# The last two head pairs' output projection written straight as token rows, in the hand-over from attention to the second feed-forward

## The chip, the cores and the metric

The kernel runs on the 8 cores of one Trainium2 chip. Each core takes one sequence of 512 tokens and holds all the weights; the cores don't exchange anything. The metric is the device time in microseconds of the slowest core, as the median of several executions.

## The reference

A block of three residual stages on x of 512 tokens by 128 features. LN is a layer norm without weights.

```python
x = x + 0.5 * ffn(LN(x))          # sum over 8 experts: (silu(x @ Wg) * (x @ Wu)) @ Wd, 128 -> 512 -> 128
x = x + attn(LN(x))               # below
x = x + 0.5 * ffn(LN(x))
# attn: 16 heads, q and k of 2 x 64 features, v of 64
P = softmax(Q1 @ K1.T / 8) - lam * softmax(Q2 @ K2.T / 8)
Y = concat_heads(P @ V) @ Wo + bo
attn = ((Y - mean) * rsqrt(var + 1e-5) * gamma + beta) * 0.2
```

## The kernel before

**Numbers.** Most products are made as three fp32r matmuls: each operand is split into a high part (a rounded copy, made by ScalarE) and a low part (the rest, made by VectorE or GpSimd), and high x high, low x high and high x low are added in PSUM (`three_pass`, L32). Transposes are matmuls with the identity in transpose mode; the value matmuls (probabilities times V) are true fp32.

**Order.** Each engine has its own program, written out by hand, and engines meet only at semaphores. So an instruction stands behind everything that its engine's program has ahead of it. Attention is a loop over 64 slots, one for a head and a tile of 128 queries (`ORDER`, L255). Slot i has scores on TensorE, `maximum` on VectorE, two exponentials on ScalarE (`exps`, L733), reciprocals and scaling, a mix of the two softmaxes (GpSimd, for every fourth slot VectorE, `mix` L560), four transposes (`transpose_p`, L906), and a copy out of PSUM (`copy_p`, ScalarE L742 or VectorE L565). After each 8 slots the two heads' values are weighed into psO (`weigh_v`, L916), split to `o_hi` (L748) and `o_lo` (L571), and projected onto psY (`project_o`, L947), which sums all pairs as [features, tokens]. There is one o_hi and one o_lo, so `high_o(g)` waits for the projection of pair g-1 (`wo_done`).

**The end of attention.** Pair 7 is done in two halves of 256 tokens. Its slots are ordered so that half 0 comes first. TensorE's steps 64 to 70 do in turn: the transposes of slots 60 to 63 (into banks of psA, free by then), `project_o(6)`, `weigh_last(0)`, `weigh_last(1)` (L927), `project_last(0)` (L940) onto psY, `turn_back(0)` (L865: two transposes make token rows of ScalarE's copy `turn_T`, L779), `project_last(1)`, `turn_back(1)`. ScalarE makes o_hi of a half (L776) and then turn_T with the bias bo; VectorE makes o_lo of both halves (L577) ahead of everything that follows.

**The norms.** VectorE then takes the statistics of y (L467, L471, L474), GpSimd makes rstd by a power (L395), VectorE scales y (L590), makes the new x_a (L598), takes the statistics of x_a, makes z (L479). TensorE turns z (`transpose_z`, L805), ScalarE makes z_hi (L690), VectorE z_lo (L484), and the second feed-forward begins, with gate and up matmuls of 512 tokens (L829). `NORMS` (L164) is the order of the norms, which GpSimd's program follows. Before the transposes of z TensorE runs turns of the identity (`keep_clock`, L800; `IDLE_TURNS`, L192): 45 ahead of half 0, 2 between, 7 ahead of the feed-forward. ScalarE loads the table of Silu with a small activation at the end of attention (L780).

Of the kernel before, what the change touches and what calls it, by code (L numbers as in the profile page):

```python
# [19 lines left out]
P = 128  # L20
# [46 lines left out]
def program(nc, m, ctx, X, Wq, bq, Wk, bk, Wv, bv, Wo, bo, gamma, beta, lam, Wg, Wu, Wd, out):  # L67
# [58 lines left out]
    o_hi, o_lo = m.sb("o_hi", [P, S], F32R), m.sb("o_lo", [P, S], F32R)  # L126
# [10 lines left out]
    psH = [psM[:, 0:HS], psO[:, 0:HS]]  # L137
    tiles = [slice(half * HALF, (half + 1) * HALF) for half in range(HALVES)]
# [22 lines left out]
    y_T_done, y_turned, y_scaled, residual_done, x2_done = (  # L161
        m.sem(n) for n in ("y_T_done", "y_turned", "y_scaled", "residual_done", "x2_done"))

    NORMS = [("z", 0, 0), ("z", 0, 1), ("z", 1, 0), ("z", 1, 1), ("y", 0, 0), ("y", 0, 1), ("z", 2, 0), ("z", 2, 1)]  # L164
# [27 lines left out]
    IDLE_TURNS = [(26, 4, 4), (22, 3, 7), (45, 2, 7)]  # L192
# [65 lines left out]
    TURNED_LAST, COPIED_LAST = SLOTS + 1, SLOTS + 2  # L258
    HALF_AT = (COPIED_LAST, COPIED_LAST + 1)
    LAST_O_HIGH, LAST_PROJECT, LAST_Y, LAST_TURN = 1, 2, 3, 3  # L260
    SPARE_T = SLOTS - HALF_SLOTS
    ATTN_STEPS = HALF_AT[1] + LAST_TURN + 1
    DVE_STEPS = COPIED_LAST + 1
# [7 lines left out]
    def turned_at(i):  # L271

        return [s for s in range(SLOTS) if min(s + TURN, TURNED_LAST) == i]

    def copied_at(i):

        return [s for s in range(SLOTS) if min(s + COPY, COPIED_LAST) == i]
# [14 lines left out]
    def half_due(i, lag):  # L292
        return HALF_AT.index(i - lag) if i - lag in HALF_AT else None

    SCALED_V, SCALED_LESS, MIXED_V = (0, 2), (2,), (3,)
    COPIED_V = (SLOTS - 3, SLOTS - 1)
# [91 lines left out]
    def _(pool):  # L390
# [61 lines left out]
        for norm in NORMS[4:]:  # L452
            norm_scale(norm)
# [4 lines left out]
    def _(dve):  # L458
# [58 lines left out]

        def feed_forward(f, x_from, x_to):
            for c in range(NC + 1):
                if c < NC:  # L520
                    hidden(NC * f + c)
                if f == 0 and c == 0:
                    low_first(2)
                if c >= 1:
                    low_h(NC * f + c - 1)
                if f == 0 and c == TAKE_ROWS:
                    small_biases()
                if f == 0 and c - 1 in A_STEP and A_STEP[c - 1][0] == "q":
                    split_q(A_PIECES.index(A_STEP[c - 1]), A_STEP[c - 1])
            for half in range(HALVES):  # L530
                at = tiles[half]
                dve.wait_ge(dT_back, HALVES * f + half + 1)
                nc.vector.scalar_tensor_tensor(x_to[:, at], psH[half].rearrange("p (j e) -> p j e", e=E), FFN_SCALE, x_from[:, at],
                                               ALU.mult, ALU.add).then_inc(x_done, 1)
# [36 lines left out]
        def low_o(g):  # L571
            dve.wait_ge(o_hi_done, g + 1)
            nc.vector.scalar_tensor_tensor(o_lo[:], psO[:], bv_s[:, g:g + 1], f32(o_hi[:]), ALU.add, ALU.subtract).then_inc(o_lo_done, 1)  # L573

        def low_last_o(half):
            dve.wait_ge(o_hi_done, LAST + half + 1)
            nc.vector.scalar_tensor_tensor(o_lo[:, cols[half]], psH[half], bv_s[:, LAST:LAST + 1], f32(o_hi[:, cols[half]]), ALU.add, ALU.subtract).then_inc(o_lo_done, 1)  # L577

        def turned_y(j):
            half, n = divmod(j, HALF)  # L580
            return psH[half][:, n * P:(n + 1) * P]
# [19 lines left out]
        def attention():  # L601
# [4 lines left out]
            for i in range(DVE_STEPS):  # L606
                if i < SLOTS:
                    maximum(i)
# [4 lines left out]
                past = SLOTS - 1 if i == SLOTS else slot_due(i, MIX_V)  # L613
                if past is not None and mixed_by_vector(past) and (past < SLOTS - 1 or i == SLOTS):
                    mix(past)
# [8 lines left out]
                for past in copied_at(i):  # L624
                    if copied_by_vector(past):
                        copy_p(past)
# [22 lines left out]
            for half in range(HALVES):  # L649
                low_z(2, half)  # L650
# [17 lines left out]
        attention()  # L668
        feed_forward(1, x_a, x_b)
# [3 lines left out]
    def _(act):  # L673
# [27 lines left out]

        def feed_forward(f):
# [12 lines left out]
            act.wait_ge(d_done, NC * (f + 1))  # L715
            for half in range(HALVES):
                nc.scalar.activation(turn_T[:, cols[half]], psD[:, cols[half]], ACT.Copy).then_inc(dT_copied, 1)
            if f == 0:
                split_high(NE, 2)
# [28 lines left out]
        def high_o(g):  # L748
            wait(act, wo_done, g)
            act.wait_ge(pv_done, g + 1)  # L750
            nc.scalar.activation(o_hi[:], psO[:], ACT.Identity, bias=bv_s[:, g:g + 1]).then_inc(o_hi_done, 1)

        def attention():
# [3 lines left out]
            for i in range(ATTN_STEPS):  # L757
                if i == COPY:
                    act.wait_ge(a_lo_done, len(A_PIECES))
                for past in copied_at(i):  # L760
                    if not copied_by_vector(past):
                        copy_p(past)
# [6 lines left out]
                if i < SLOTS:  # L769
# [22 lines left out]
        attention()  # L792
        for half in range(HALVES):
# [5 lines left out]
    def _(pe):  # L799
        def keep_clock(turns):  # L800

            for _ in range(turns):
                nc.tensor.matmul(psT[:, 0], ident[:], ident[:], start=True, stop=True, is_transpose=True)  # L803

        def transpose_z(n):  # L805
            if n == 1:
                pe.wait_ge(bias_done, 7)
            for half in range(HALVES):
                keep_clock(IDLE_TURNS[n][half])
                for j in range(HALF):  # L810
                    pe.wait_ge(z_done, J * n + half * HALF + j + 1)
                    last = nc.tensor.matmul(psH[half][:, j * P:(j + 1) * P], z[:, half * HALF + j], ident[:], start=True, stop=True,
                                            is_transpose=True)
                last.then_inc(zT_done, 1)
# [29 lines left out]
        def feed_forward(f, n):  # L844
            keep_clock(IDLE_TURNS[n][HALVES])
# [94 lines left out]
        def project_last(half):  # L940
            if half == 1:
                pe.wait_ge(y_T_done, 1)
            pe.wait_ge(o_lo_done, LAST + half + 1)
            three_pass(nc, psY[:, cols[half]], wo_hi[:, LAST], wo_lo[:, LAST], o_hi[:, cols[half]], o_lo[:, cols[half]],
                       False, True, same_group=half == 1).then_inc(wo_done, 1)

        def project_o(g):  # L947
            pe.wait_ge(o_lo_done, g + 1)
            three_pass(nc, psY[:], wo_hi[:, g], wo_lo[:, g], o_hi[:], o_lo[:], g == 0, g == PAIRS - 1).then_inc(wo_done, 1)

        def attention():
# [6 lines left out]
            for i in range(ATTN_STEPS):  # L958
# [25 lines left out]
        transpose_z(2)  # L984
# [28 lines left out]
```

## Time and profile before

| | us |
|---|---|
| median of 3 runs | 335.43 |
| lowest and highest run | 335.09, 349.78 |
| the profiled execution | 335.48 |
| its span on the slowest core (core 4) | 333.3 |
| spans of the 8 cores | 332.0 to 333.3 |

The span runs from the first to the last instruction of a core; the time of an execution holds 2.2 us more around it. Times in rows are counted from the start of core 4's span. In a timeline row, the first number is the start, the second the duration of the group (all in us), then the engine, the line of the kernel, the operation, output and inputs with their shapes, and the count; in brackets how long the engine was idle before it, and who released it. PE is TensorE, PEld its weight loads, DVE VectorE, ACT ScalarE, POOL GpSimd. A true fp32 matmul shows as two records (the value line L922 has 112 for 56 matmuls).

### The profile page before, as it was taken

The page shows a single profiled execution, that of the slowest core. Times are in us where ns is not written, and L with a number is a line of the kernel's source. Part 1 is how long each engine was busy: PE and PEld are TensorE (multiplying, and loading weights), DVE is VectorE, ACT ScalarE, POOL GpSimd, SP SyncE. Part 2 cuts the span into 40 slices and gives each one's busy share as a digit, 9 for nine tenths or more (in the row PEclk, how much of TensorE's full clock was granted, in tenths as well). Part 3 has the DMA queues.
Part 4 walks back from the last instruction along what each step waited for, and adds up shares of the span by engine and source line. Part 5 has one row for each costly group of instructions (what it writes and reads, how often), then busy time and mean ns, then how long its engine had stood idle before and what let it go on. Part 6 is the DMA issues. An engine that isn't in the chain of part 4 may idle for free.

```text
span 333.3 us, 5208 instructions; the slowest of 8 cores (332.0 to 333.3 us)
## 1 busy us (share of the span) xinstructions
PE 319.3 (96%) x1652; PEld 216.0 (65%) x1652; DVE 262.1 (79%) x496; ACT 259.1 (78%) x566; POOL 218.8 (66%) x203
## 2 busy tenths in 40 slices
PE   8999999999898999999999999999898999999996
PEld 8688788887455554555554555554467788888884
DVE  3876789886889898899988888988896676666663
ACT  2878888884689987999989899898854377777762
POOL 2535677993199796999998898879952135555510
PEclk9999999999999999999999999999999999999999
DMA  6486756430000030000300000000000003332000
GB/s 158 154 219 126 213 141 156 115 94 3 0 2 2 0 94 3 0 0 2 84 15 0 0 2 1 3 0 0 2 0 4 0 0 84 104 95 96 3 0 31
DMA packets 21532, 16.73 MB, mean 50 GB/s; under 512 B 3289, under 2 KB 17410, under 8 KB 21506
## 3 DMA queue, kind: packets, MB, share of 16 engines
q1 hardware_dynamic: 21506, 16.41, 18.5%
q8 instruction: 13, 0.21, 0.3%
q14 instruction: 13, 0.11, 0.1%
HBM read 16.14 MB, written 0.26 MB: 49 GB/s over the span
## 4 chain that ended last, share of the span: by engine, by line
PE 82%; DVE 11%; ACT 3%; POOL 1%; issue 1%; DVEq 0%; POOLq 0%; ACTq 0%
PE psA L896 13%; PE psA L35 9%; PE psO L922 8%; PE psA L36 8%; PE psA L39 8%; PE psT L913 8%; PE psY L35 5%; PE psY L39 5%; PE psY L36 5%; DVE neg_max L550 3%; PE psM L35 3%; PE psT L803 2%; DVE e L557 2%; PE psM L39 2%; PE psM L36 2%; DVE k_lo L540 1%
## 5 line engine op out<-in xcount | busy, mean ns | idle before, releaser
L550 DVE TENSOR_REDUCE neg_max<-psA 128x1 f32<-128x512 f32 x128 | 82.0, 682 | 10.5 <-PE psA L896 10.0
L739 ACT ACTIVATE e<-psA,neg_max 128x512 f32<-128x512 f32 x128 | 87.2, 695 | 3.1 <-DVE neg_max L550 2.5
L512 DVE TENSOR_TENSOR e<-psA,e 128x512 f32<-128x512 f32 x64 | 44.2, 691 | 36.1 <-ACT e L695 26.4
L430 POOL TENSOR_TENSOR e<-e 128x512 f32<-128x512 f32 x48 | 63.2, 1316 | 5.6
L695 ACT ACTIVATE e<-psA 128x512 f32<-128x512 f32 x64 | 38.3, 599 | 24.6 <-PE psA L39 22.7
L424 POOL TENSOR_SCALAR e<-e,recips 128x512 f32<-128x512 f32 x48 | 42.2, 879 | 18.6 <-DVE recips L554 18.5
L746 ACT ACTIVATE room<-psT 128x512 f32<-128x512 f32 x60 | 36.6, 610 | 9.2 <-PE psT L913 9.0
L402 POOL TENSOR_TENSOR wd_lo<-raw_d,wd_hi 128x512 fp32r<-128x512 f32 x15 | 20.9, 1394 | 31.9 <-ACT wd_hi L680 31.9
L913 PE MATMUL psT<-ident,e 128*128 128x128 f32 x240 | 39.3, 286 | 0.1
L913 PEld LDWEIGHTS psT<-ident,e 128*128 128x128 f32 x240 | 25.2, 140 | 21.9 <-issue 20.1
L402 POOL TENSOR_TENSOR wg_lo<-raw_g,wg_hi 128x512 fp32r<-128x512 f32 x15 | 21.9, 1460 | 20.7 <-ACT wg_hi L680 20.7
L896 PEld LDWEIGHTS psA<-k_hi,q_hi 64*128 64x128 f32 x128 | 11.9, 183 | 34.2 <-issue 17.8
L896 PE MATMUL psA<-k_hi,q_hi 64*128 64x512 f32 x128 | 32.0, 496 | 0.3 <-ACT e L739 0.3
L922 PE MATMUL psO<-room,v_sb 128*64 128x512 f32 x112 | 29.8, 616 | 1.3 <-DVE o_lo L573 1.3
L426 POOL TENSOR_SCALAR e<-e,recips,minus_lam 128x512 f32<-128x512 f32 x39 | 30.5, 782 | 0.2
L739 ACT ACTIVATION_READ_ACCUMULATOR e<-psA,neg_max 128x1 f32 x128 | 27.3, 213 | 0.0
L402 POOL TENSOR_TENSOR wu_lo<-raw_u,wu_hi 128x512 fp32r<-128x512 f32 x15 | 22.9, 1527 | 4.7 <-ACT wu_hi L680 4.7
L896 PE MATMUL psA<-k_hi,q_lo 64*128 64x512 f32 x128 | 25.5, 392 | 0.0
L896 PE MATMUL psA<-k_lo,q_hi 64*128 64x512 f32 x128 | 25.4, 391 | 0.0
L35 PE MATMUL psA<-z_hi,wg_hi 128*128 128x512 f32 x63 | 25.0, 397 | 0.2 <-POOL wu_lo L402 0.2
L36 PE MATMUL psA<-z_hi,wg_lo 128*128 128x512 f32 x63 | 25.0, 396 | 0.0
L35 PE MATMUL psA<-z_hi,wu_hi 128*128 128x512 f32 x63 | 24.8, 394 | 0.0
(178 smaller groups left out, 724.1 us busy)
## 6 DMA issues: line engine op xcount, KB each, us to landing
raw_g<-in_L_ffn_Wg_dram SPq DMA_DIRECT2D x16, 256.0 KB, 3.1
raw_u<-in_L_ffn_Wu_dram SPq DMA_DIRECT2D x16, 256.0 KB, 3.7
raw_d<-in_L_ffn_Wd_dram SPq DMA_DIRECT2D x16, 256.0 KB, 4.8
room<-in_L_attn_Wq_dram SPq DMA_DIRECT2D x4, 256.0 KB, 7.7
room<-in_L_attn_Wk_dram SPq DMA_DIRECT2D x4, 256.0 KB, 7.0
room<-in_L_attn_Wv_dram SPq DMA_DIRECT2D x2, 256.0 KB, 5.9
room<-in_L_attn_Wo_dram SPq DMA_DIRECT2D x2, 256.0 KB, 5.8
x_a<-in_L_attn_X_dram SPq DMA_DIRECT2D x2, 128.0 KB, 2.5
```

The lines of the kernel that those rows point to most:

```text
L35: nc.tensor.matmul(out, w_hi, m_hi, start=start, stop=False, skip_group_check=same_group)
L36: nc.tensor.matmul(out, w_lo, m_hi, start=False, stop=False, skip_group_check=same_group)
L39: return nc.tensor.matmul(out, w_hi, m_lo, start=False, stop=stop, skip_group_check=same_group)
L402: nc.gpsimd.tensor_tensor(w_lo[k][:, u % RING], raw[k][:, u % RING], f32(w_hi[k][:, u % RING]), ALU.subtract).then_inc(w_split, 1)
L424: nc.gpsimd.tensor_scalar(e1[:, i % E1], e1[:, i % E1], r1, 1.0, ALU.mult, ALU.mult).then_inc(e1_scaled, 1)
L430: nc.gpsimd.tensor_tensor(e1[:, i % E1], e1[:, i % E1], e2[:, i % E2], ALU.add).then_inc(probs_pool, 1)
L512: nc.vector.tensor_tensor(hid[:, g % 2], psU[g % 2], gate[:, g % 2], ALU.mult).then_inc(hid_done, 1)
L550: nc.vector.tensor_reduce(neg_max[:, i % E1, n:n + 1], psA[i % 2][:, n], axis=AX_X, op=ALU.max, negate=True).then_inc(max_done, 1)
L739: nc.scalar.activation(e, psA[i % 2][:, n], ACT.Exp, bias=neg_max[:, i % E1, n:n + 1], accum_out=sums[:, i % E1, n:n + 1]).then_inc(exp_do ...
L896: last = nc.tensor.matmul(psA[i % 2][:, softmax], q[rows, n, at], k[rows, n], start=step == 0, stop=step == 2)
L913: last = nc.tensor.matmul(bank_t(i)[:, kt], e1[:, i % E1, kt * P:(kt + 1) * P], ident[:], start=True, stop=True, is_transpose=True)
L922: last = nc.tensor.matmul(psO[head * D:(head + 1) * D], v_sb[:, kt, h], probs_kq[:, h % HB, kt], start=(kt == 0), stop=(kt == J - 1))
```

## The change

Only the end of attention is rewritten; a few constants with it.

- o_hi and o_lo get two buffers (`OB = 2`). `high_o(g)` waits for the projection of pair g-2.
- psY now sums pairs 0 to 5 only. ScalarE copies it to `turn_T` with the bias, all 512 tokens in one activation, ahead of its last copies of probabilities.
- `turn_rows(half)` brings two tiles of turn_T as token rows into a row sum psR (psY for half 0, psT for half 1), by a matmul with the identity that isn't in transpose mode, so that later matmuls can add to it.
- `project_rows(g, half)` adds pairs 6 and 7: for each tile of 128 tokens the o slice is the stationary side and Wo's 128 columns are the moving side, three matmuls per tile. The rows of y are then read by VectorE where they are; `project_o(6)`, `project_last`, the ScalarE copies of halves and `turn_back` of attention are gone.
- Order on TensorE: transposes of slots 60 to 63, `weigh_last(0)`, rows of half 0, `weigh_last(1)`, rows of half 1, transposes of z half 0, 6 turns of the identity, transposes of z half 1. The 45, 2 and 7 turns are gone.
- Order on ScalarE: turn_T, copies of slots 59 and 60, the table load for Silu, copy of 62, o_hi of half 0, copy of 63, o_hi of half 1.
- Order on VectorE: reciprocals of slot 63, o_lo of pair 6, the mix of slot 63, copy of slot 61, the residual, o_lo of half 0, the output of half 0 complete, o_lo of half 1, statistics of x_a half 0, statistics of y half 1, z of half 0, scale of y half 1, z_lo of half 0, output of half 1, statistics, z and z_lo of half 1.

```diff
     psH = [psM[:, 0:HS], psO[:, 0:HS]]
+    psR = [psY[:, 0:HS].rearrange("p (j e) -> p j e", e=E), psT[:]]
+    psR = [rows[:, 0:HALF] for rows in psR]
     tiles = [slice(half * HALF, (half + 1) * HALF) for half in range(HALVES)]
     cols = [slice(half * HS, (half + 1) * HS) for half in range(HALVES)]
...
-    NORMS = [("z", 0, 0), ("z", 0, 1), ("z", 1, 0), ("z", 1, 1), ("y", 0, 0), ("y", 0, 1), ("z", 2, 0), ("z", 2, 1)]
+    y_T_done, rows_done, y_scaled, residual_done, x2_done = (
+        m.sem(n) for n in ("y_T_done", "rows_done", "y_scaled", "residual_done", "x2_done"))
+
+    NORMS = [("z", 0, 0), ("z", 0, 1), ("z", 1, 0), ("z", 1, 1), ("y", 0, 0), ("z", 2, 0), ("y", 0, 1), ("z", 2, 1)]
...
-    IDLE_TURNS = [(26, 4, 4), (22, 3, 7), (45, 2, 7)]
+    IDLE_TURNS = [(26, 4, 4), (22, 3, 7)]
+    END_TURNS = (6, 6)
...
-    COPIED_V = (SLOTS - 3, SLOTS - 1)
+    COPIED_V = (SLOTS - 3,)
...
 
         def output_stats(half):
-            dve.wait_ge(y_turned, half + 1)
+            dve.wait_ge(rows_done, half + 1)
             norm_stats(("y", 0, half), turned_y)
 
         def scale_output(half):
...
+
+        def attention_end():
+            reciprocals(SLOTS - 1)
+            low_o(LAST - 1)
+            mix(SLOTS - 1)
+            copy_p(SLOTS - 3)
             nc.vector.scalar_tensor_tensor(x_a[:], beta_b[:].to_broadcast([P, J, E]), ATTN_SCALE, x_b[:],
                                            ALU.mult, ALU.add).then_inc(residual_done, 1)
             low_last_o(0)
-            low_last_o(1)
             dve.wait_ge(residual_done, 1)
             output_stats(0)
             scale_output(0)
-            output_stats(1)
             output(0)
+            low_last_o(1)
             dve.wait_ge(x2_done, 1)
             norm_stats(("z", 2, 0), lambda j: x_a[:, j])
+            output_stats(1)
+            norm_z(("z", 2, 0), lambda j: x_a[:, j])
             scale_output(1)
+            low_z(2, 0)
             output(1)
             dve.wait_ge(x2_done, 2)
             norm_stats(("z", 2, 1), lambda j: x_a[:, j])
-            for half in range(HALVES):
-                norm_z(("z", 2, half), lambda j: x_a[:, j])
-            for half in range(HALVES):
-                low_z(2, half)
+            norm_z(("z", 2, 1), lambda j: x_a[:, j])
+            low_z(2, 1)
 
         def first_norms(n, x):
...
-            wait(act, wo_done, g)
+            wait(act, wo_done, g - OB + 1)
             act.wait_ge(pv_done, g + 1)
-            nc.scalar.activation(o_hi[:], psO[:], ACT.Identity, bias=bv_s[:, g:g + 1]).then_inc(o_hi_done, 1)
+            nc.scalar.activation(o_hi[:, g % OB], psO[:], ACT.Identity, bias=bv_s[:, g:g + 1]).then_inc(o_hi_done, 1)
+
+        def high_last_o(half):
+            act.wait_ge(wo_done, LAST - OB + 1)
+            act.wait_ge(pv_done, LAST + half + 1)
+            nc.scalar.activation(o_hi[:, LAST % OB, cols[half]], psH[half], ACT.Identity, bias=bv_s[:, LAST:LAST + 1]).then_inc(o_hi_done, 1)
...
-                if i < SLOTS:
-                    exps(i)
+                exps(i)
                 if (g := pair_due(i, O_HIGH)) is not None:
                     high_o(g)
-                if (half := half_due(i, LAST_O_HIGH)) is not None:
-                    act.wait_ge(wo_done, LAST)
-                    act.wait_ge(pv_done, LAST + half + 1)
-                    nc.scalar.activation(o_hi[:, cols[half]], psH[half], ACT.Identity, bias=bv_s[:, LAST:LAST + 1]).then_inc(o_hi_done, 1)
-                if (half := half_due(i, LAST_Y)) is not None:
-                    act.wait_ge(wo_done, LAST + half + 1)
-                    nc.scalar.activation(turn_T[:, cols[half]], psY[:, cols[half]], ACT.Identity, bias=bo_s[:]).then_inc(y_T_done, 1)
+
+        def attention_end():
+            act.wait_ge(wo_done, LAST - 1)
+            nc.scalar.activation(turn_T[:], psY[:], ACT.Identity, bias=bo_s[:]).then_inc(y_T_done, 1)
+            copy_p(SLOTS - COPY)
+            copy_p(SLOTS - COPY + 1)
             nc.scalar.activation(act_warm[:], ident[:, 0:1], ACT.Silu)
+            copy_p(SLOTS - 2)
+            high_last_o(0)
+            copy_p(SLOTS - 1)
+            high_last_o(1)
...
+                nc.tensor.matmul(room_, ident[:], ident[:], start=True, stop=True, is_transpose=True)
+
+        def transpose_half(n, half):
+            if n < 2:
+                keep_clock(IDLE_TURNS[n][half])
+            for j in range(HALF):
+                pe.wait_ge(z_done, J * n + half * HALF + j + 1)
+                last = nc.tensor.matmul(psH[half][:, j * P:(j + 1) * P], z[:, half * HALF + j], ident[:], start=True, stop=True,
+                                        is_transpose=True)
+            last.then_inc(zT_done, 1)
 
         def transpose_z(n):
             if n == 1:
                 pe.wait_ge(bias_done, 7)
             for half in range(HALVES):
...
-        def project_last(half):
-            if half == 1:
+        def turn_rows(half):
+            if half == 0:
                 pe.wait_ge(y_T_done, 1)
-            pe.wait_ge(o_lo_done, LAST + half + 1)
-            three_pass(nc, psY[:, cols[half]], wo_hi[:, LAST], wo_lo[:, LAST], o_hi[:, cols[half]], o_lo[:, cols[half]],
-                       False, True, same_group=half == 1).then_inc(wo_done, 1)
+            else:
+                wait_copied(SPARE_T)
+            for n in range(HALF):
+                at = half * HS + n * P
+                nc.tensor.matmul(psR[half][:, n], turn_T[:, at:at + P], ident[:], start=n == 0, stop=False, skip_group_check=True)
+
+        def project_rows(g, half):
+            pe.wait_ge(o_lo_done, g + (half + 1 if g == LAST else 1))
+            for n in range(HALF):
+                at = slice(half * HS + n * P, half * HS + (n + 1) * P)
+                hi, lo = o_hi[:, g % OB, at], o_lo[:, g % OB, at]
+                nc.tensor.matmul(psR[half][:, n], hi, wo_hi[:, g], start=False, stop=False, skip_group_check=True)
+                nc.tensor.matmul(psR[half][:, n], hi, wo_lo[:, g], start=False, stop=False, skip_group_check=True)
+                last = nc.tensor.matmul(psR[half][:, n], lo, wo_hi[:, g], start=False, stop=g == LAST, skip_group_check=True)
+            if g == LAST:
+                last.then_inc(rows_done, 1)
...
-                if i in HALF_AT:
-                    weigh_last(HALF_AT.index(i))
-                if (half := half_due(i, LAST_TURN)) is not None:
-                    pe.wait_ge(y_T_done, half + 1)
-                    turn_back(half).then_inc(y_turned, 1)
-                if (half := half_due(i, LAST_PROJECT)) is not None:
-                    project_last(half)
+
+        def attention_end():
+            transpose_p(SPARE_T)
+            transpose_p(SPARE_T + 1)
+            transpose_p(SPARE_T + 2)
+            transpose_p(SPARE_T + 3)
+            weigh_last(0)
+            turn_rows(0)
+            project_rows(LAST - 1, 0)
+            project_rows(LAST, 0)
+            weigh_last(1)
+            turn_rows(1)
+            project_rows(LAST - 1, 1)
+            project_rows(LAST, 1)
+            transpose_half(2, 0)
+            keep_clock(END_TURNS[0], psA[1][:, 1, 0:P])
+            transpose_half(2, 1)
 
```

The parts left out are the changed order in `NORMS`, which GpSimd follows, the removal of the helpers that placed the old steps 64 to 70 in the loops, renamed semaphores, and two functions taken out of `feed_forward` without a change to it.

## Rows read from the trace of the kernel before

**Rows 1.** The page, the chain that ended last, shares of the span by engine.

```profile
PE 82%; DVE 11%; ACT 3%; POOL 1%; issue 1%; DVEq 0%; POOLq 0%; ACTq 0%
```

**Rows 2.** The chain of waits in order of time: start us, us, what.

```profile
252.38 0.47 ACT o_hi L776
252.86 0.48 ACT turn_T L779
...
253.93 0.51 DVE bn L467 x2
...
262.66 0.23 PE psA L35
```

**Rows 3.** Timeline of TensorE from the last slots to the first gate matmul.

```profile
241.73 0.66 PE L913 MATMUL psT<-ident,e 128*128 128x128 f32 x4
...
242.31 1.94 PE L922 MATMUL psO<-room,v_sb 128*64 128x512 f32 x8
...
248.60 1.95 PE L936 MATMUL psM<-room,v_sb 128*64 128x256 f32 x16
...
250.38 1.90 PE L936 MATMUL psO<-room,v_sb 128*64 128x256 f32 x16
...
252.43 0.28 PE L36 MATMUL psY<-o_hi,wo_lo 128*128 128x256 f32 x1
...
252.54 0.28 PE L39 MATMUL psY<-o_lo,wo_hi 128*128 128x256 f32 x1
...
255.02 5.08 PE L803 MATMUL psT<-ident 128*128 128x128 f32 x45
...
262.42 0.48 PE L35 MATMUL psA<-z_hi,wg_hi 128*128 128x512 f32 x1
```

**Rows 4.** Timeline of VectorE, GpSimd and ScalarE around the last slot.

```profile
244.65 0.66 DVE L557 TENSOR_SCALAR e<-e,recips,minus_lam 128x512 f32<-128x512 f32 x1
...
245.12 1.32 POOL L430 TENSOR_TENSOR e<-e 128x512 f32<-128x512 f32 x1
245.18 0.69 ACT L751 ACTIVATE o_hi<-psO,bv_s 128x512 fp32r<-128x512 f32 x1 [0.77 <-PE psY L39]
...
245.35 1.64 DVE L562 SCALAR_TENSOR_TENSOR e<-e,recips 128x512 f32<-128x512 f32 x1
...
246.91 0.74 DVE L573 SCALAR_TENSOR_TENSOR o_lo<-psO,bv_s,o_hi 128x512 fp32r<-128x512 f32 x1
```

**Rows 5.** The mix's line over the whole run: duration ns min/median/max, first and last start.

```profile
L562 DVE SCALAR_TENSOR_TENSOR e<-e,recips x16: 724/732/1716, 102.0 to 245.3; 128x512 f32<-128x512 f32 x16
```

**Rows 6.** Timeline of ScalarE, VectorE and GpSimd from the last outputs to z_hi.

```profile
250.65 0.47 ACT L776 ACTIVATE o_hi<-psM,bv_s 128x256 fp32r<-128x256 f32 x1 [2.75 <-PE psM L936]
251.16 0.48 DVE L577 SCALAR_TENSOR_TENSOR o_lo<-psM,bv_s,o_hi 128x256 fp32r<-128x256 f32 x1 [1.71 <-ACT o_hi L776]
...
254.71 1.28 ACT L780 ACT_TABLE_LOAD   x1
...
254.82 0.60 DVE L590 SCALAR_TENSOR_TENSOR y<-psM,mv,gamma_b 128x128 f32<-128x128 f32 x2
...
255.06 0.70 POOL L395 TENSOR_TENSOR rstd<-var_eps,minus_half 128x2 f32<-128x2 f32 x1 [8.62 <-DVE var_eps L474]
255.34 0.49 DVE L467 BATCH_NORM_STATS2 bn<-psO 128x6 f32<-128x128 f32 x2
...
258.46 0.61 DVE L598 SCALAR_TENSOR_TENSOR x_a<-y,rstd,x_a 128x128 f32<-128x128 f32 x2
...
260.91 0.60 DVE L479 TENSOR_SCALAR z<-x_a,mv,rstd 128x128 f32<-128x128 f32 x2 [0.32 <-POOL rstd L395]
...
261.43 0.42 DVE L484 TENSOR_TENSOR z_lo<-psM,z_hi 128x256 fp32r<-128x256 f32 x1
...
261.94 0.38 ACT L690 ACTIVATE z_hi<-psO 128x256 fp32r<-128x256 f32 x1 [0.54 <-PE psO L812]
```

**Rows 7.** Windows: length, busy us of PE, PEld, DVE, ACT, POOL, PEclk, DMA, GB/s.

```profile
256.00:258.00 2.00, 2.00 (x21) 2.00 (x20) 1.86 (x11) 0.20 (x1) 0.81 (x2) 1.00 0.00 0
...
330.00:331.00 1.00, 0.53 (x4) 0.21 (x3) 0.71 (x2) 0.04 (x1) 0.00 (x0) 1.00 0.00 0
331.00:332.00 1.00, 0.00 (x0) 0.00 (x0) 0.04 (x1) 0.00 (x0) 0.00 (x0) 0.97 0.37 124
```

More of the change, by code:

```diff
@@ L125, in program @@
     raw_o = room[:, QK + V:QK + V + O].rearrange("p (g e) -> p g e", e=E)
-    o_hi, o_lo = m.sb("o_hi", [P, S], F32R), m.sb("o_lo", [P, S], F32R)
+    OB = 2
+    o_hi, o_lo = m.sb("o_hi", [P, OB, S], F32R), m.sb("o_lo", [P, OB, S], F32R)
     gate, hid = e1[:, 0:2], e1[:, 2:4]
@@ L271, in turned_at @@
     def turned_at(i):
-        return [s for s in range(SLOTS) if min(s + TURN, TURNED_LAST) == i]
+        return [i - TURN] if i >= TURN else []
     def copied_at(i):
-        return [s for s in range(SLOTS) if min(s + COPY, COPIED_LAST) == i]
+        return [i - COPY] if i >= COPY else []
     def pair_due(i, lags):
@@ L451, in _ @@
                 split_low(LATE_U, LATE_STEP[i])
-        for norm in NORMS[4:]:
+        for norm in (("y", 0, 0), ("z", 2, 0), ("y", 0, 1), ("z", 2, 1)):
             norm_scale(norm)
@@ L516, in low_h, with back_to_x @@
             nc.vector.tensor_tensor(h_lo[g % NH], hid[:, g % 2], f32(h_hi[g % NH]), ALU.subtract).then_inc(h_lo_done, 1)
+        def back_to_x(f, x_from, x_to):
+            for half in range(HALVES):
+                at = tiles[half]
+                dve.wait_ge(dT_back, HALVES * f + half + 1)
+                nc.vector.scalar_tensor_tensor(x_to[:, at], psH[half].rearrange("p (j e) -> p j e", e=E), FFN_SCALE, x_from[:, at],
+                                               ALU.mult, ALU.add).then_inc(x_done, 1)
         def feed_forward(f, x_from, x_to):
@@ L529, in feed_forward @@
                     split_q(A_PIECES.index(A_STEP[c - 1]), A_STEP[c - 1])
-            for half in range(HALVES):
[L531 to L534, printed above, removed]
+            back_to_x(f, x_from, x_to)
         def low_m(use, psM_=psM[:]):
@@ L605, in attention @@
                 low_m(use, bank)
-            for i in range(DVE_STEPS):
-                if i < SLOTS:
-                    maximum(i)
+            for i in range(SLOTS):
+                maximum(i)
                 if i == 0:
@@ L612, in attention @@
                     reciprocals(past)
-                past = SLOTS - 1 if i == SLOTS else slot_due(i, MIX_V)
-                if past is not None and mixed_by_vector(past) and (past < SLOTS - 1 or i == SLOTS):
+                past = slot_due(i, MIX_V)
+                if past is not None and mixed_by_vector(past):
                     mix(past)
@@ L700, in high_h, with turn_copies @@
             nc.scalar.activation(h_hi[g % NH], hid[:, g % 2], ACT.Copy).then_inc(h_hi_done, 1)
+        def turn_copies():
+            for half in range(HALVES):
+                nc.scalar.activation(turn_T[:, cols[half]], psD[:, cols[half]], ACT.Copy).then_inc(dT_copied, 1)
         def feed_forward(f):
@@ L715, in feed_forward @@
             act.wait_ge(d_done, NC * (f + 1))
-            for half in range(HALVES):
-                nc.scalar.activation(turn_T[:, cols[half]], psD[:, cols[half]], ACT.Copy).then_inc(dT_copied, 1)
+            turn_copies()
             if f == 0:
@@ L756, in attention @@
                 high_m(use, bank)
-            for i in range(ATTN_STEPS):
+            for i in range(SLOTS):
                 if i == COPY:
@@ L760, in attention @@
                 for past in copied_at(i):
-                    if not copied_by_vector(past):
-                        copy_p(past)
+                    copy_p(past)
                 if i - M_READ in M_AT:
@@ L799, in _, with keep_clock @@
     def _(pe):
-        def keep_clock(turns):
+        def keep_clock(turns, room_=psT[:, 0]):
             for _ in range(turns):
-                nc.tensor.matmul(psT[:, 0], ident[:], ident[:], start=True, stop=True, is_transpose=True)
+                nc.tensor.matmul(room_, ident[:], ident[:], start=True, stop=True, is_transpose=True)
[7 more added lines that the diff above has]
+            last.then_inc(zT_done, 1)
         def transpose_z(n):
@@ L808, in transpose_z @@
             for half in range(HALVES):
[L809 to L814, printed above, removed]
+                transpose_half(n, half)
         def first_gate_up():
@@ L938, in weigh_last @@
             last.then_inc(pv_done, 1)
[L940 to L941 removed]
+        def turn_rows(half):
+            if half == 0:
                 pe.wait_ge(y_T_done, 1)
[L943 to L945 removed]
+            else:
[13 more added lines that the diff above has]
+                last.then_inc(rows_done, 1)
         def project_o(g):
             pe.wait_ge(o_lo_done, g + 1)
[L949 removed]
+            three_pass(nc, psY[:], wo_hi[:, g], wo_lo[:, g], o_hi[:, g % OB], o_lo[:, g % OB], g == 0, g == LAST - 2).then_inc(wo_done, 1)
         def attention():
@@ L957, in attention @@
             score(0)
-            for i in range(ATTN_STEPS):
+            for i in range(SLOTS):
                 if i + 1 < SLOTS:
```

28 lines of the change are left out of this document (9 added, 19 removed).

## The prediction, made before the changed kernel was run

> **What bounds the kernel now.** I read the page first, for who holds the end: TensorE holds 82% of the chain that ended last and VectorE 11% [rows 1]. The change touches none of the long stages, only the hand-over from attention to the second feed-forward, so the question is which engine holds the end there. I read the chain of waits in order of time for that. It is on TensorE until about 252.4 us, goes over ScalarE and back, and from 253.93 us it is on VectorE almost without a break, until the second feed-forward's matmuls step at 0.23 us from 262.66 us [rows 2]. After that TensorE is the bound to the end, and a change that starts that stage earlier by some time ends the kernel earlier by as much. Everything is therefore counted to one event: the first gate matmul, 262.42 us before [rows 3]. The timeline of each engine gives the durations.
>
> The tail before is in three parts: TensorE's transposes, value matmuls and last projections (to 252.8 us), a first turn back (y of half 0 is read by VectorE from 253.93 us), and a VectorE chain of 8.5 us from there to the first gate matmul.
>
> **Part 1: the wait of the last-but-one output goes.** With two o buffers ScalarE no longer waits for the sixth projection. Its o_hi stood 0.77 us behind PE psY [rows 4]; it now starts right after the last exponential, near 244.42 us, and ends at 245.12. VectorE has ended the scaling of slot 63 at 244.65+0.66=245.31, takes o_lo (0.74) and starts the last mix at about 246.0 instead of 245.35. That looks like a delay of 0.66 us for the last transposed slot, but the mix took 1.64 us, while the same line takes 732 ns in its median [rows 4, 5]: it ran beside the GpSimd add that ended at 245.12+1.32=246.44. Before, 0.55 us of it lay behind that add. I let it end at 247.1 instead of 246.99 (bounds 246.75, if it were never slowed, and 247.65, if it keeps its whole 1.64). The four transposes of slot 63 follow at about 247.15, and the next instruction comes 0.58 us behind a group of four, as at 241.73 to 242.31 [rows 3]. The value matmuls of half 0 thus start at 247.75 instead of 248.60. What went from between is the seventh pair's three-pass projection, 0.9 us. **Gain 0.85 us** (0.3 to 1.2).
>
> ScalarE's new order costs nothing on the path: turn_T (0.7), two copies (0.6 each) and the table load of 1.28 us with 0.2 behind it [rows 6] take it from 245.2 to about 248.6, the copy of slot 62 to 249.2; it is wanted again at 249.8. Its cover is 0.6 us. If the value matmuls came earlier still, that table load would be late next. VectorE's copy of slot 61 and the residual end by 248.5 and are wanted at 250.3.
>
> **Part 2: rows straight from the projection.** The value matmuls take 2.05 us from first start to ScalarE's o_hi (248.60 to 250.65) and free TensorE after 1.78 us (248.60 to 250.38) [rows 3, 6]. So o_hi starts at 249.80, takes 0.47; o_lo follows at 250.31, takes 0.48; the last projection may start at 250.83. In between, TensorE puts in turn_rows, two true fp32 matmuls of 128 columns. None stands in the trace. A true fp32 matmul is two records (the value matmuls are: eight records for two key tiles of two heads), so four records; at 0.11 each, the cadence at which weights go in (45 turns in 5.08 us), that is 0.44 us, and at the value matmuls' rate (1.95 us for 16 records of 256 columns, two side by side: 0.12 for a record of 128 on the whole array) 0.49. I take 0.5 (0.4 to 0.9, if nothing overlaps) [rows 3]. Then six matmuls for the seventh pair and six for the last.
>
> Here is the largest unknown: an fp32r matmul with a moving side of only 128 columns. The narrowest of before has 256, and the next starts 0.11 us behind it (252.43, 252.54) [rows 3]. The low bound is 0.11 each, since each loads its own weights at that cadence. The high bound is the rate of true fp32: a group of eight value records lasts 1.94 us, 0.97 for 512 columns of two heads side by side, so 0.24 for 128 columns with the start of the group in it; I use 0.21 [rows 3]. I take 0.11, the nearest row, same operands and engine. Then: free at 249.53, turned 250.05, seventh pair to 250.7, last pair 250.83 + 5x0.11 + 0.28, and 0.10 until VectorE sees it. **y of half 0 is ready at 251.76 instead of 253.93: 2.17 us earlier**, with 0.85 from part 1 and 1.3 from the ScalarE copy, the turn back and the wait behind the other half's value matmuls (250.38 to 252.2) that are gone.
>
> Half 1: value matmuls at 251.65, o_hi at 253.7 to 254.17. Its o_lo is now queued on VectorE **behind the whole output of half 0**: statistics to scale 0.89, scale 0.52, then it must wait for GpSimd's power, which ends 1.83 us after y is there (253.93 to 255.06+0.70), 0.61 for the output less 0.08 of overlap, so 2.40 behind 251.76: 254.2 to 254.68. TensorE adds 0.83+0.1, and y of half 1 is there at 255.66, against 255.34 before (both from [rows 6] durations). It comes later, not earlier.
>
> **Part 3: the new VectorE order.** From y0 to the output of half 1 the old chain took 258.46-253.93=4.53 us [rows 2, 6]. The new one has in it what lay in covers before: the uncovered wait for the power 0.46 (the second statistics filled it), o_lo of half 1 0.46, a wait for y1 0.15, the z of half 0 0.52 (it filled the last wait for GpSimd), a wait of 0.33 for the transposed z (0.81 us from the end of z to that of z_hi, 260.91+0.60 to 261.94+0.38, with the scale of y1 as its cover) and its z_lo, 0.42 less overlap, 0.34; less 0.1 of small gaps. Sum 2.1, so about 6.6 us, and the output of half 1 starts at 251.76+6.6=258.35, against 258.46. From there nothing changes: statistics, power, z, transpose, z_hi; the z of half 0 no longer fills the power's 0.9 us, but nothing else does, so it is idle. **The first gate matmul comes at 262.3: gain 0.1 us** (loss of 0.5 to gain of 0.8 from the bounds of part 1 and turn_rows, which all go through y0). Nearly the whole head start of half 0 goes into VectorE work that was hidden.
>
> **Part 4: TensorE's idle turns.** 45 identity turns (5.08 us) and nine more are taken out, six come in [rows 3]. They cost nothing on the path where they stood. But without them TensorE has work until 255.6, then z of half 0 with six turns from about 257.0 to 258.2, and nothing until the other z at about 261.2: some 3 us empty, 1.9 of 6.8 busy. Before, it was busy from 256 to 260 at a granted clock of 1.00 [rows 7]. What a pause does is seen at the program's end: core 4 was busy 0.53 us in the microsecond to 331, and the clock fell within the next one and stood at 0.50 (1.2 of 2.4 GHz) in that after [rows 7]. Other cores held it for 3.5 us and more behind their last instruction. Eight cores must all hold it, and the slowest counts. I expect that at least one falls. The price: a chunk of six gate and up matmuls is 6x0.23=1.4 us at full clock and 2.8 at half; for one chunk **+1.4 us** (0 if the feed-forward starts before the fall, 2.8 for two chunks). No row shows how soon it comes back, so this is an estimate.
>
> The Trainium skill, TensorE: Matmul & The Clock Gate, section Part 4: PE-mode transpose, holds that transposes don't count as busy for the clock. By that rule the turns never held anything and taking them out would be free, 335.4 us; but 256 to 260 us has nothing else on TensorE and stands at 1.00, so the trace speaks against it. The same page's section Why this matters for your kernels warns against idle gaps between bursts, which sets the clock back to half: a rule against this change, and by it the 1.4 us is due.
>
> **Sum.** The profiled execution took 335.48 us, 333.3 of span and 2.2 around it; the median is 335.43, so the two are the same. 335.48-0.1+1.4 = **336.8 us**. That is a change that can't be told from none: 2% is 6.7 us here, about what a measurement of this kernel can tell from no change.
>
> **Rivals.**
> *Narrow fp32r runs at the true fp32 rate (33%).* For: no row shows it at 128 columns, and the kernel as it stands never goes below 256. Against: two neighbouring widths, 512 and 256, both go at one column per cycle (0.23 and 0.11). Then the seventh pair of half 0 ends at 251.3 and the last at 252.6, y0 is at 252.85; half 1's rows take 2.5 us, y1 is at 257.8, and VectorE waits 1.25 us for it. The chain from y1 is 6.6 us, so the gate matmul comes at 264.4, +2.0: 337.5 with the clock held and 338.9 with one chunk at half. It decides from about 0.13 us per matmul upwards.
> *The clock holds (22%)*, with 0.11 us matmuls: the turns and transposes in the middle are enough. Then 335.48-0.1, 335.4 us. It is the case that isn't slower; with the bounds of part 1 it reaches down to 334.7.
> *It does less than it says (5%)*: the seventh pair's o_lo stays behind the mix or the table load is in the way of half 0's o_hi; y0 then moves by 0.6 less, about 337.4.
> *Slower by over 2%, one mechanism (2%)*: the clock falls and stays at half through the first third of the feed-forward, some ten chunks; each costs about 1.4 us, and it decides from five chunks at 1.4 (7 us).
>
> **How the numbers follow.** Forecast 38%, rivals 33, 22, 5 and 2. The range from 334.9 to 339.3 holds the forecast, the clock rival but its lower edge, and the narrow matmul with one chunk at half; above it stand two chunks at half with narrow matmuls slow. Faster by over 2% would need 6.7 us from a stretch of 10 us whose VectorE chain stays; I give it 1%, slower 3%, within 2% 96%.
>
> **What the profile after would show.** PE L913 and the value matmuls of half 0 at about 247.7; y0's first statistics at 251.8 (252.8 if narrow matmuls are slow, seen at once in the starts of the row projections, 0.11 or 0.21 apart); o_lo of half 1 on VectorE right behind x_a of half 0; x_a of half 1 at 258.3; a granted clock below 1.00 between 259 and 266 on one or more cores, with gate matmuls 0.45 apart. I am wrong if x_a of half 1 comes earlier than 257.5, which would mean that the VectorE order costs less than summed, or if all cores keep 1.00.

## The result, and the profile after

| | before | after |
|---|---|---|
| executions counted, us | 335.09 to 335.51 | 336.63, 337.63, 337.63 |
| profiled execution, span of its slowest core, us | 335.48, 333.3 | 337.63, 335.5 |
| mean granted clock of the cores | 0.998 to 1.000 | 0.984 to 0.989 |

The ratio is 1.0056, 95% interval 1.0042 to 1.0070: slower by 1.9 us, where the sum had 1.3 (336.8 against 335.48), and less than 2%. Executions in which some cores ran at a much lower clock than in the others of the same kernel (three of the changed kernel, 351.6 to 352.1 us, with two cores at 0.90; nearly all of experiment 6) are left out here and in every ratio below. In the two executions of 337.63 us one core (core 4 here) and three cores have a mean clock of 0.984; in that of 336.63 us none is below 0.988. So a part of the loss comes and goes from one execution to the next.

The page's chain that ended last, shares by engine, is less TensorE's than in [rows 1]:

```profile
PE 73%; DVE 13%; POOL 8%; ACT 4%; issue 2%; DVEq 0%; POOLq 0%
```

This isn't the change's cost. Between 120 and 240 us, ahead of the stretch that was rewritten, the chain holds about 79 us of TensorE where it held 105, and yet attention takes as long: ScalarE's last exponential starts at 243.67 us, and at 243.64 before. The chain only goes another way there.

The timeline of core 4 of the changed kernel, part 1 of the prediction, beside [rows 4]: o_hi no longer waits, o_lo goes ahead of the mix, and the mix is shorter by about what it starts later.

```profile
244.39 0.69 ACT L756 ACTIVATE o_hi<-psO,bv_s 128x512 fp32r<-128x512 f32 x1
...
245.16 1.33 POOL L425 TENSOR_TENSOR e<-e 128x512 f32<-128x512 f32 x1
...
245.28 0.73 DVE L571 SCALAR_TENSOR_TENSOR o_lo<-psO,bv_s,o_hi 128x512 fp32r<-128x512 f32 x1
...
245.94 1.11 DVE L560 SCALAR_TENSOR_TENSOR e<-e,recips 128x512 f32<-128x512 f32 x1
```

TensorE in the same trace, beside [rows 3]. The rows of y of half 0 are made between 249.63 and 251.7; the short fp32r matmuls of the last pair start 0.11 us apart (251.13, 251.25), so 128 columns cost what 256 cost before. Then it waits 1.32 us and 2.33 us for z, and the first gate matmul starts 0.12 us later than before. The second starts 0.59 us behind it and the next ones are 0.43 us apart, until 267:

```profile
247.75 1.95 PE L953 MATMUL psM<-room,v_sb 128*64 128x256 f32 x16
...
249.63 0.71 PE L964 MATMUL psY<-ident,turn_T 128*128 128x128 f32 x4
...
251.13 0.27 PE L973 MATMUL psY<-wo_hi,o_lo 128*128 128x128 f32 x1
251.25 0.28 PE L971 MATMUL psY<-wo_hi,o_hi 128*128 128x128 f32 x1
...
256.98 0.73 PE L822 MATMUL psM<-ident,z 128*128 128x128 f32 x2 [1.32 <-DVE z L474]
257.51 1.49 PE L815 MATMUL psA<-ident 128*128 128x128 f32 x6
261.33 0.73 PE L822 MATMUL psO<-ident,z 128*128 128x128 f32 x2 [2.33 <-DVE z L474]
262.54 0.80 PE L35 MATMUL psA<-z_hi,wg_hi 128*128 128x512 f32 x1 [0.47 <-ACT z_hi L692]
...
266.55 0.63 PE L35 MATMUL psA<-z_hi,wu_hi 128*128 128x512 f32 x1
266.97 0.44 PE L36 MATMUL psA<-z_hi,wu_lo 128*128 128x512 f32 x1
267.25 0.39 PE L39 MATMUL psA<-z_lo,wu_hi 128*128 128x512 f32 x1
```

VectorE in the same trace, beside [rows 6]: y of half 0 is read 2.08 us earlier than the 253.93 of before, y of half 1 0.36 later, and the output of half 1 starts at 258.51, where it started at 258.46. Two waits are new on it, for GpSimd's power (0.37) and for z_hi (0.47).

```profile
251.85 0.50 DVE L462 BATCH_NORM_STATS2 bn<-psY 128x6 f32<-128x128 f32 x2 [1.05 <-PE psY L973]
...
253.72 0.61 DVE L597 SCALAR_TENSOR_TENSOR x_a<-y,rstd,x_a 128x128 f32<-128x128 f32 x2 [0.37 <-POOL rstd L390]
...
255.70 0.50 DVE L462 BATCH_NORM_STATS2 bn<-psT 128x6 f32<-128x128 f32 x2
...
258.17 0.42 DVE L479 TENSOR_TENSOR z_lo<-psM,z_hi 128x256 fp32r<-128x256 f32 x1 [0.47 <-ACT z_hi L692]
258.51 0.61 DVE L597 SCALAR_TENSOR_TENSOR x_a<-y,rstd,x_a 128x128 f32<-128x128 f32 x2
```

Windows of core 4 of the changed kernel (columns as in [rows 7]): the clock falls while TensorE waits for the first z and is back only in the microsecond from 267.

```profile
256.00:257.00 1.00, 0.02 (x1) 0.02 (x1) 0.93 (x6) 0.00 (x0) 0.61 (x2) 0.91 0.00 0
258.00:260.00 2.00, 1.00 (x5) 0.60 (x3) 1.73 (x8) 0.14 (x1) 0.00 (x0) 0.50 0.00 0
...
266.00:267.00 1.00, 1.00 (x4) 0.71 (x4) 0.29 (x1) 0.16 (x1) 0.00 (x0) 0.50 0.00 0
267.00:268.00 1.00, 1.00 (x6) 0.84 (x5) 0.23 (x1) 0.96 (x2) 0.00 (x0) 0.97 0.00 0
```

All eight cores fell; the other seven held through the first pause, fell between 257 and 260 us in the second, and were back between 264 and 267. On all eight the first seven to ten matmuls of the feed-forward ran at half clock, and the time from the gate matmul to the end of the span is 72.4 to 73.0 us, where it was 70.9 to 71.1: 1.5 to 2.1 us more.

### The profile page after: what moved, and what is told of

Read it like the earlier page. It is cut to its first block, busy times and chain, and to the rows that moved or that the text cites. A ratio compares the mean times of both kernels' runs of the same rounds, so it can differ in the third digit from the quotient of the medians.

```text
span 335.5 us, 5147 instructions; the slowest of 8 cores (333.2 to 335.5 us)
## 1 busy us (share of the span) xinstructions
PE 318.9 (95%) x1623; PEld 215.2 (64%) x1623; DVE 261.4 (78%) x495; ACT 259.2 (77%) x566; POOL 218.9 (65%) x203
## 4 chain that ended last, share of the span: by engine, by line
PE 73%; DVE 13%; POOL 8%; ACT 4%; issue 2%; DVEq 0%; POOLq 0%
PE psA L913 10%; PE psA L35 9%; PE psA L36 9%; PE psA L39 8%; PE psO L939 5%; PE psT L930 5%; PE psY L35 5%; PE psY L39 5%; PE psY L36 5%; DVE neg_max L548 4%; POOL e L425 3%; PE psM L35 2%; POOL e L419 2%; PE psT L815 2%; DVE e L555 2%
## 5 line engine op out<-in xcount | busy, mean ns | idle before, releaser
L397 POOL TENSOR_TENSOR wd_lo<-raw_d,wd_hi 128x512 fp32r<-128x512 f32 x15 | 20.2, 1345 | 32.6 <-ACT wd_hi L682 32.6
L397 POOL TENSOR_TENSOR wu_lo<-raw_u,wu_hi 128x512 fp32r<-128x512 f32 x15 | 23.6, 1576 | 4.5 <-ACT wu_hi L682 4.5
```

The costliest lines, as they stand in the source:

```text
L397: nc.gpsimd.tensor_tensor(w_lo[k][:, u % RING], raw[k][:, u % RING], f32(w_hi[k][:, u % RING]), ALU.subtract).then_inc(w_split, 1)
```

## The experiments

For each kernel I took three distances from the timelines of all eight cores, as medians; cores differ by at most 0.04 us, by 0.2 where the clock falls. E is the start of ScalarE's last exponential, y0 the first statistics of y, G the first gate matmul.

| kernel | E to y0 | y0 to output of half 1 | E to G | ratio to before, interval |
|---|---|---|---|---|
| before | 10.30 | 4.53 | 18.79 | 1 |
| after | 8.16 | 6.51 | 18.70 | 1.0056 (1.0042 to 1.0070) |
| turns_back | 8.16 | 6.52 | 18.60 | 0.9991 (0.9982 to 0.9999) |
| turns_middle_only | 8.16 | 6.51 | 18.55 | 1.0009 (0.9998 to 1.0020) |
| turns_first_only | 8.16 | 6.52 | 18.56 | 1.0042 (1.0027 to 1.0057) |
| before_no_turns | 10.30 | 4.52 | 19.55 | 1.0061 (1.0042 to 1.0080) |
| turns_and_low_z_later | 8.16 | 5.96 | 18.05 | 0.9973 (0.9962 to 0.9984) |
| z_later | 8.16 | 5.64 | 17.75 | 0.9968 (0.9957 to 0.9979) |
| one_buffer_wait | 8.47 | 6.51 | 18.92 | 0.9999 (0.9991 to 1.0008) |
| mix_first | 8.15 | 6.52 | 18.59 | 0.9993 (0.9984 to 1.0001) |

z_later, one_buffer_wait, mix_first and turns_first_only ran on another chip, on which the kernel before takes 343.55 us with all cores at a mean clock of 0.96; their ratios are against that.

**1. The turns back.** One edit to the changed kernel:

```diff
+            keep_clock(11, psA[1][:, 1, 0:P])
             transpose_half(2, 0)
-            keep_clock(END_TURNS[0], psA[1][:, 1, 0:P])
+            keep_clock(30, psA[1][:, 1, 0:P])
             transpose_half(2, 1)
+            keep_clock(7, psA[1][:, 1, 0:P])
```

> The changed kernel with TensorE kept at work by turns of the identity: 11 ahead of the transposes of z half 0, 30 (for 6) between the halves, 7 ahead of the feed-forward. Theory (the loss is TensorE at 1.2 GHz over the first chunks of the feed-forward): granted clock 1.00 on all cores through 255 to 268 us, first gate matmul at 262.3 to 262.4 us, and 335.3 to 335.5 us, the time of the kernel before. Rival (the new end itself costs the 2 us, through its VectorE order, and the clock only goes with it): the clock holds and the time stays at 337 or above. If the added turns are in the way of the transposes, the gate matmul moves later by up to 0.3 us.

Measured 335.24 us, just below what was expected, and the kernel before 335.50 beside it. The clock stood at 1.00 on all cores from 254 to 269 us; core 2, the slowest:

```profile
256.00:257.00 1.00, 1.00 (x11) 1.00 (x11) 0.83 (x6) 0.00 (x0) 0.69 (x1) 1.00 0.00 0
258.00:260.00 2.00, 2.00 (x20) 2.00 (x19) 1.61 (x7) 0.38 (x1) 0.00 (x0) 1.00 0.00 0
```

```profile
257.82 3.44 PE L815 MATMUL psA<-ident 128*128 128x128 f32 x30
...
262.71 0.48 PE L35 MATMUL psA<-z_hi,wg_hi 128*128 128x512 f32 x1
```

So the loss is the clock's, all of it, and what is left of the change is a gain of 0.3 us (by the interval between 0 and 0.6). The rival is refuted. G moves by 0.1 us too: a pair of transposes of z takes 0.58 us at full clock and 0.73 at half.

**2. The turns out of the kernel before**, `IDLE_TURNS` last entry (0, 2, 7).

> The kernel before with its 45 turns ahead of the last transposes of z taken out, and nothing else. Theory (those turns alone hold the clock): TensorE is then idle from 255.2 to 260.4 us, the clock falls to 0.50 on every core, the first gate matmul comes at 262.5 to 262.7 us, and the first 10 to 20 matmuls of the feed-forward are 0.43 us apart: 337.5 to 338.5 us, slower by 2 to 3 us. Rival (the fall in the changed kernel comes from something else in it, its short matmuls for instance): 335.4 us and 1.00.

Measured 337.64 us, slower by 2.0 us. Core 2, the slowest:

```profile
255.00:257.00 2.00, 0.31 (x2) 0.07 (x2) 1.90 (x11) 1.32 (x2) 1.20 (x2) 0.87 0.01 4
257.00:259.00 2.00, 0.00 (x0) 0.00 (x0) 1.83 (x9) 0.00 (x0) 0.93 (x2) 0.50 0.00 0
...
265.00:267.00 2.00, 2.00 (x6) 1.56 (x6) 0.66 (x1) 0.60 (x1) 0.00 (x0) 0.57 0.00 0
```

The same fall without any of the new matmuls, on all eight cores, and nearly the same loss, but made up in another way. G itself is 0.76 us later, more than the 0.1 to 0.3 expected, since the seven turns left ahead of the feed-forward run at half clock in its way (1.70 us from 261.95, where they took 0.93). Behind G the clock is soon back: at most eight matmuls were slow, on core 6 none behind the first, where 10 to 20 were expected, and that costs 0.2 to 1.6 us by core.

**3. Which pause it is.** (0, 30, 0) and (11, 6, 0) in place of the turns of experiment 1.

> The changed kernel with 30 turns of the identity between the two z halves instead of 6, and none ahead of the first half or of the feed-forward. If the 3 us pause between the halves alone lets the clock fall, all cores but core 4 hold 1.00 here and the time is 335.3 to 335.8 us. If the 1.4 us pause ahead of the first half is enough for some cores (core 4's clock fell at 256.9 us, ahead of the first transposes of z), those cores run at 0.50 for some microseconds from there, recover during the 30 turns, and the time is 335.5 to 336.5 us. Rival (turns cost nothing and keep nothing): no change, 337.

> The changed kernel with 11 turns ahead of the transposes of z half 0 and the 6 between the halves as they are, none ahead of the feed-forward. If the pause of 3 us between the halves is what lets the clock fall, every core falls there or stands at 0.50 by the first gate matmul as in the changed kernel, and the time is 337.0 to 337.7 us. If the empty 1.4 us ahead of the first half were the larger part, most cores hold and the time is below 336.

With the middle filled: no core's clock stands at half in its profile, though TensorE waits 1.3 us for the first z; the executions counted took 335.4 to 336.3 us. In six of these seven, one to three cores had a mean clock of 0.993 to 0.995, 13 cores of 56 in all, and their spans are 333.3 (0.993) and 333.9 us (0.995) in the mean, against 332.3 of the others. That these cores fell in the first pause isn't seen, as none of these executions was profiled; it is the only pause above 1 us that is left in this stretch, and the cost is 1.0 to 1.6 us on such a core. With only the start filled, all cores fell in or behind the second pause, and the ratio is 1.0042, which is 336.9 us for a kernel before of 335.5, just below the 337.0 expected. In that kernel core 5 (first) held the full clock through two empty microseconds, and core 2 (second) didn't:

```profile
257.00:259.00 2.00, 1.10 (x8) 0.75 (x7) 1.65 (x7) 0.39 (x1) 0.35 (x1) 1.00 0.00 0
259.00:261.00 2.00, 0.00 (x0) 0.00 (x0) 1.13 (x7) 0.00 (x0) 0.69 (x1) 1.00 0.00 0
261.00:263.00 2.00, 1.47 (x5) 1.00 (x6) 0.69 (x3) 0.39 (x1) 0.00 (x0) 0.90 0.00 0
```

```profile
257.00:259.00 2.00, 1.09 (x8) 0.75 (x7) 1.65 (x7) 0.38 (x1) 0.34 (x1) 1.00 0.00 0
259.00:261.00 2.00, 0.00 (x0) 0.00 (x0) 1.13 (x7) 0.00 (x0) 0.69 (x1) 0.81 0.00 0
261.00:263.00 2.00, 1.48 (x4) 1.03 (x5) 0.67 (x2) 0.38 (x1) 0.00 (x0) 0.50 0.00 0
```

The long pause is the main part. The short one is a smaller part, which differs from execution to execution.

**4. Where the head start of half 0 goes.** With turns, which kept the clock at 1.00 up to the feed-forward on all cores of both versions: z_lo of half 0 moved on VectorE; then z of half 0 moved too. The edit of the first:

```diff
-            low_z(2, 0)
             output(1)
             dve.wait_ge(x2_done, 2)
             norm_stats(("z", 2, 1), lambda j: x_a[:, j])
+            low_z(2, 0)
```

> The changed kernel with turns (11, 23, 7) and one move on VectorE: z_lo of half 0 is taken from ahead of the output of half 1 to behind its statistics, where VectorE waits 0.8 us for GpSimd's power. Theory (the head start of half 0 is lost to VectorE work on the path): x_a of half 1 starts 0.9 us earlier, at 257.6 instead of 258.5 us, the first gate matmul at 261.5, and the time is 334.4 to 334.7 us, 0.8 to 1.0 below the kernel before. Rival (the end is set by the arrival of y of half 1, not by this order): x_a of half 1 moves by less than 0.3 us and the time is 335.2 or above.

> As the version with turns and z_lo moved, but z of half 0 is moved too, behind the statistics of x_a half 1, so that VectorE does between y1 and the output of half 1 only its statistics and its scale; turns (32, 3, 7). Theory (each piece of VectorE work ahead of that output counts in full): the output of half 1 waits for GpSimd's power of y1 instead, which is 0.3 us earlier than it starts with z ahead of it; z of half 0 falls into the wait for the last power as in the kernel before. So 0.2 to 0.4 us below the version with z_lo moved alone, 1.1 to 1.3 below the kernel before: 334.2 to 334.4 us. Rival (the transposes of half 0 now come too late and crowd the last ones): no gain, 334.7 or above.

y0 to the output of half 1 fell from 6.52 to 5.96 and 5.64 us, and E to G by 0.55 and 0.85. The first version took 334.72 us, 0.9 below the kernel before (by the ratio) and 0.5 below turns_back. x_a came 0.56 us earlier, not 0.9: the wait for z_hi that went was 0.32 us in turns_back (0.47 only with transposes at half clock), and the output now stands 0.1 us behind its own scale. The second one's timeline, core 7, has the only wait left on that path:

```profile
255.15 0.49 DVE L462 BATCH_NORM_STATS2 bn<-psT 128x6 f32<-128x128 f32 x2
...
256.94 0.61 DVE L597 SCALAR_TENSOR_TENSOR x_a<-y,rstd,x_a 128x128 f32<-128x128 f32 x2 [0.29 <-POOL rstd L390]
...
258.46 0.60 DVE L474 TENSOR_SCALAR z<-x_a,mv,rstd 128x128 f32<-128x128 f32 x2
```

Its ratio, 0.9968, was taken on the other chip; it is 334.4 us for a kernel before of 335.5. Both beat both kernels; that the second beats the first by the 0.3 us of its trace isn't shown by times, whose intervals overlap.

**5. The second o buffer, and the order of the mix.** With turns; `high_o(6)` waits for the sixth pair's projection again, and, in a kernel of its own, `mix` ahead of `low_o`.

> The changed kernel with turns (11, 30, 7), and o_hi of the seventh pair made to wait for the sixth pair's projection again, as with one buffer. Theory (part 1 of the prediction): o_hi starts 0.7 to 0.8 us later (245.2 instead of 244.4), o_lo and the mix behind it move by as much, less what the mix gains by then running alone; the value matmuls of half 0 start 0.3 to 0.6 us later and so does everything behind: 335.6 to 335.9 us against the 335.2 of turns_back. Rival (the wait was free, since the transposes of slot 63 or ScalarE's table load set the start of half 0): no difference, below 0.1 us.

> The changed kernel with turns (11, 30, 7), with the mix of slot 63 ahead of o_lo of the seventh pair on VectorE, as before. Theory (a mix beside GpSimd's add hardly moves until the add has ended, so taking o_lo first costs nothing): the mix starts at 245.3 and lasts 1.6 us instead of 1.1, ends within 0.1 us of where it ended, and the time stays within 0.2 us of turns_back, 335.1 to 335.4. Rival (o_lo ahead of it is 0.7 us on the path): the value matmuls start 0.5 to 0.7 us earlier and the time is 334.6.

With the wait back, ScalarE's o_hi stands 0.76 us (0.77 in [rows 4]), and the mix, which now starts behind GpSimd's add, takes 0.74 us:

```profile
245.21 1.32 POOL L425 TENSOR_TENSOR e<-e 128x512 f32<-128x512 f32 x1
245.27 0.69 ACT L756 ACTIVATE o_hi<-psO,bv_s 128x512 fp32r<-128x512 f32 x1 [0.76 <-PE psY L39]
245.99 0.75 DVE L571 SCALAR_TENSOR_TENSOR o_lo<-psO,bv_s,o_hi 128x512 fp32r<-128x512 f32 x1 [0.59 <-ACT o_hi L756]
...
246.66 0.74 DVE L560 SCALAR_TENSOR_TENSOR e<-e,recips 128x512 f32<-128x512 f32 x1
```

E to y0 is 0.31 us longer and E to G 0.32. The times agree in direction only (0.9999 against 0.9991 on another chip and 0.9993 on the same one, intervals overlapping). With the mix first it starts at 245.27, takes 1.64 us and ends at 246.91, and nothing moves: 8.15 and 18.59. So in the new order the second buffer is worth 0.3 us, and with it the order beside the add is worth nothing.

That isn't yet the share that the buffer has in the gain over the kernel before. Before, with one buffer but the mix first, the mix ended at 245.35+1.64=246.99 us [rows 4]; in the changed kernel it ends at 245.94+1.11=247.05. The buffer has moved nothing there: it makes up for o_lo being ahead of the mix. What has moved is what stands between that and the value matmuls of half 0, 1.61 us before (to 248.60) and 0.70 after (to 247.75). Before, the seventh pair's projection stood there, from 247.71 to 248.60:

```profile
247.71 0.50 PE L35 MATMUL psY<-o_hi,wo_hi 128*128 128x512 f32 x1
...
248.27 0.40 PE L39 MATMUL psY<-o_lo,wo_hi 128*128 128x512 f32 x1
```

By these rows one buffer with the mix first would be as fast as two; no run has that combination.

**6. The four on one chip.** Four kernels were measured again on one chip, for a common base.

> The same kernel as turns_back, on one chip with the next three, so that all four stand against the same runs of before. 0.1 to 0.5 us below the kernel before, as there (ratio 0.9991).

> The same kernel as turns_and_low_z_later. By the theory that VectorE's work ahead of the output of half 1 counts in full, 0.6 to 0.8 us below turns_back_again, and 0.8 to 1.0 below the kernel before.

> The same kernel as z_later. Its trace has x_a of half 1 5.63 us behind the first statistics of y half 0, against 5.95 with z_lo moved alone. If that 0.3 us reaches the end it is 0.2 to 0.4 us below low_z_again; if not, within 0.1 us of it.

> The same kernel as one_buffer_wait. By its first measurement (ratio 0.9999 against 0.9991) the second o buffer is worth about 0.3 us: 0.2 to 0.4 us above turns_back_again. By the rival, that the wait is free, within 0.1 us of it. The prediction's own size for this step was 0.3 to 0.6 us with the mix counted.

There is no ratio, and the times are inconclusive: medians of 357.21 to 357.72 us, the kernel before 357.83. None of the four expectations on time was tested by this. The distances came out the same to 0.01 us: E to G 18.61, 18.05, 17.76 and 18.92.

## Why the prediction was right, and where not

- **Part 1**, 0.85 us: the value matmuls start at 247.75 as forecast; E to them fell by 0.90. But the heading gave it to the wait that goes. By experiment 5 the wait's 0.3 us only pay for o_lo's new place, and by the rows at its end the whole 0.9 is the seventh pair's projection, gone from between, which the text names only as an aside. No run takes that projection out by itself. So the size was right, and the cause that the heading gives for it was not. The table load on ScalarE stayed under its cover (o_hi of half 0 waited 0.92 us for TensorE).
- **Part 2**: y0 251.76 forecast, 251.85 measured; y1 255.66 and 255.70; turn_rows 0.5 and 0.47 (249.63 to 250.10); short fp32r matmuls 0.11. The rival that they run at the rate of true fp32 fell here.
- **Part 3**: the chain of 6.6 us was 6.66 on core 4 and 6.51 in the median, against 4.53. The head start of 2.1 us ends as 0.1 us at G, and 0.19 with the clock held. Experiment 4 shows the mechanism: taking two pieces off the path gives back 0.9 of the 2.0 us. The waits sized 0.46 for the power and 0.33 for z_hi showed as 0.37 and 0.47 (0.32 with the clock held): on core 4 the two errors nearly cancel, which is luck.
- **Part 4, the term that was mis-sized.** The direction was right, and the price of 1.4 us, one chunk of six matmuls at half clock, was the step that failed: seven to ten matmuls were slow. Core 4 ran its first ten at 0.43 us for 0.23, 10 x 0.2 = 2.0 us, and from the gate matmul to the end of the span took 335.5-262.54=73.0 us for 70.9. By experiment 1 the fall costs 2.2 us in all (1.0056-0.9991=0.0065 of 335.5). "At least one core" was all eight. That the fall on core 4 came ahead of the first z, 1.2 us into that wait, was not foreseen.
- The Trainium skill's page TensorE: Matmul & The Clock Gate, Part 4: PE-mode transpose, holds that transposes don't count for the clock. Experiment 1 contradicts it: on core 2, TensorE runs nothing but transposes from 255.91 to 262.71 us, the clock stays at 1.00, and without the turns it falls. With the Trainium skill's rule against idle gaps, on the same page, section Why this matters for your kernels, experiments 2 and 3 agree: the clock fell in pauses, and filling them held it.

## What to carry to other kernels

When a half of the work is made ready earlier, write down the serial engine's order behind it: here VectorE work that had lain in waits moved onto the path and took the 2.1 us. Work that fills a wait for another engine should stay there. When filler on TensorE is taken out, count the pauses that are left and price the fall by the work that then runs at half clock, on the slowest core, not by the pause: here seven to ten matmuls, or seven turns and up to eight matmuls in experiment 2.

## What the runs showed that I had not expected

- Recovery is slow: core 4's clock was down from 256.8 to 267.0 us, and the last 4.4 us of that were ten matmuls of the feed-forward without a gap between them.
- Of two cores with the same two empty microseconds, one fell in them and one behind them. So one core's trace doesn't tell whether a pause is safe.
- A 128x512 mix of VectorE takes 0.74 us alone and 1.64 or 1.11 beside GpSimd's add of the same size, each time ending 0.55 us behind it.
